# Second aggregation of a two-layer graph network: four segments of sorted edges in place of three

**Trace summary.** The page is one execution under the profiler, slowest core; times in us unless marked ns, Lnnn a source line. Parts: engine busy times, 40 slices in busy tenths (PEclk is TensorE's granted clock), DMA queues, the critical chain, the costliest instruction groups (busy, mean ns, idle before and its releaser), DMA issues. The chain is left out here.

```text
span 3173.8 us, 48091 instructions
## 1 busy us (share of the span) xinstructions
PE 2465.9 (78%) x11859; PEld 1946.8 (61%) x11860; DVE 1419.1 (45%) x3574; ACT 965.7 (30%) x2337; POOL 1829.1 (58%) x1901
## 2 busy tenths in 40 slices
PE   0555665666666499999997946489976999999998
PEld 0334444544444366666655946486655888888897
DVE  6322224988863234444435946484661222222222
ACT  4766333333333234444441000003541111111122
POOL 4777777777777777777777777730454222222222
PEclk9877877788889789999998977798988999999999
DMA  6333334333333312222225735353554444444464
GB/s 217 100 104 106 104 106 129 106 104 106 104 106 104 91 64 74 76 84 69 66 74 156 207 98 168 120 145 111 202 168 136 117 102 118 104 117 111 109 181 134
DMA packets 217912, 372.73 MB, mean 117 GB/s; under 512 B 48901, under 2 KB 146542, under 8 KB 216815
## 3 DMA queue, kind: packets, MB, share of 16 engines
q0 software_dynamic: 82928, 157.51, 18.9%
q1 hardware_dynamic: 77100, 154.03, 14.4%
q10 hardware_dynamic: 57812, 60.35, 6.6%
HBM read 290.03 MB, written 81.71 MB: 117 GB/s over the span
## 5 line engine op out<-in xcount | busy, mean ns | idle before, releaser
L899 POOL DMA_INDIRECT sorted_edges<-arena x768 | 743.7, 968 | 244.2 <-issue 237.8
L338 POOL DMA_INDIRECT arena<-xn_rows,arena x784 | 741.3, 945 | 247.3 <-issue 228.2
L668 PE MATMUL psum<-arena 128*128 x1984 | 598.2, 464 | 350.3 <-ACT arena L403 324.4
L668 PEld LDWEIGHTS psum<-arena 128*128 128x128 f32 x1984 | 446.7, 232 | 501.8 <-issue 426.1
L403 ACT ACTIVATE arena<-arena 128x256 f32<-128x256 f32 x784 | 333.9, 496 | 557.3 <-DMA arena<-xn_rows,arena 557.3
L1172 PE MATMUL psum<-arena,acc 128*65 128x128 f32 x2720 | 313.2, 277 | 137.8 <-DVE arena L1325 69.6
L1172 PEld LDWEIGHTS psum<-arena,acc 128*65 128x65 f32 x2720 | 299.9, 139 | 151.4 <-DVE arena L1325 76.1
L1325 DVE SCALAR_TENSOR_TENSOR arena<-psum,acc 128x512 f32<-128x512 f32 x340 | 252.5, 744 | 140.8 <-DMA acc<-sorted_edges 121.2
L1746 PE MATMUL psum<-xr 128*128 128x256 f32 x1344 | 298.5, 380 | 1.0 <-DVE xr L1954 1.0
L1757 PE MATMUL psum<-arena,xr 128*128 x1344 | 297.0, 379 | 0.0
L570 DVE TENSOR_TENSOR acc<-acc,psum 128x256 f32 x248 | 103.5, 417 | 395.2 <-PE psum L668 395.0
(11 more groups left out here) (302 smaller groups left out, 3232.2 us busy)
## 6 DMA issues: line engine op xcount, KB each, us to landing
xr<-in_f_W_dram SPq DMA_DIRECT2D x63, 1024.0 KB, 5.0
acc<-sorted_edges ACTq DMA_DIRECT2D x340, 132.0 KB
arena<-in_attr_dram SPq DMA_DIRECT2D x28, 924.0 KB
arena<-xn_rows,arena POOLq DMA_INDIRECT x784, 2.7
sorted_edges<-arena POOLq DMA_INDIRECT x784
arena<-hidden_parts SPq DMA_DIRECT2D x7, 1792.0 KB, 8.4
arena<-dispatched SPq DMA_DIRECT2D x42, 265.0 KB, 2.7
arena<-in_f_W_dram SPq DMA_DIRECT2D x8, 1024.0 KB, 9.9
```

The source lines that it names most:

```text
L338: pool.indirect_dma_start(out=rows[:, c, :], out_offset=None, in_=xn_d, in_offset=bass.IndirectOffsetOnAxis(ap=idx[:, c:c + 1], axis=0)).t ...
L668: last = nc.tensor.matmul(psum[:, bank(u), 0:D], hot[:, u, c, :], rows[:, ds(slots[k] + c, 1), :].squeeze(1), start=c == 0, stop=c == RUN - 1)
L899: pool.indirect_dma_start(out=edges_d, out_offset=bass.IndirectOffsetOnAxis(ap=pos_i[:, c:c + 1], axis=0), in_=stage[:, q % 2, c % SC, :], ...
```

**Old kernel.**

- median of 3 runs: 3187.64 us (3178.63 to 3187.69)
- the profiled execution: 3175.5 us, span 3173.8 us
- TensorE busy: 2465.9 us (78%)
- GpSimd busy: 1829.1 us (58%)
- VectorE busy: 1419.1 us (45%)
- gathers of the first aggregation (L338): 784, 945 ns each
- scatters of the attribute rows (L351, L899): 784, some 969 ns each
- one-hots of the second aggregation (L1325): 340, 744 ns each

**Reference program.**

```python
def l0_gnn(x, src, dst, w):                     # first aggregation
    msgs = w[:, None] * x[src]
    x_neigh = segment_sum(msgs, dst, 6250)
    out = x @ w_self.T + x_neigh @ w_neigh.T
    return out / maximum(norm(out, axis=1), 1e-12)

def l1_gnn(x, src, edge_attr, u, batch):        # second aggregation
    sums = segment_sum(edge_attr, src, 6250)
    counts = segment_sum(ones(100000), src, 6250)
    agg = sums / maximum(counts, 1.0)[:, None]
    h = relu(concat([x, agg, u[batch]], axis=1) @ W1 + b1)
    return h @ W2 + b2

x = x + l0_gnn(layernorm(x), src, dst, edge_weight)
x = x + l0_ffn(layernorm(x))                    # shared + 4 experts, top 2
x = x + l1_gnn(layernorm(x), src, edge_attr_64, ...)
x = x + l1_ffn(layernorm(x))                    # 8 experts, top 2
```

**Change tried.** The columns are cut into four segments instead of three. The tables that go with a segment (counts by source tile, item table, scan of the ranks) are made four times, and the items in all become 388 instead of 340. The iterations of the second aggregation that wait for a segment begin at 0, 11, 16 and 20 of 24; before they began at 0, 10 and 16 of 21.

```diff
-SEGMENTS = ((0, 448), (448, 672), (672, NC))
+SEGMENTS = ((0, 532), (532, 688), (688, 744), (744, NC))
 ITEMS4 = tuple((c1 - c0) // RUN + NT - 1 for c0, c1 in SEGMENTS)
 NL = sum(ITEMS4)
 ITS4 = NL // STEP4
```

**Effect.** The kernel needs nearly the same time, 0.27% more.

| | before | changed |
|---|---|---|
| median of 19 runs each | 3185.49 us | 3195.13 us |
| lowest to highest | 3176.24 to 3188.64 us | 3172.51 to 3198.54 us |
| ratio | | 1.0027, 95% interval 1.0015 to 1.004 |
| the profiled execution, span | 3173.8 us | 3172.5 us |

The change costs 9.6 us by the medians, between 5 and 13 us by the interval. The two profiled executions do not show it: the changed one happens to be among the shortest of its kernel. So the two traces are read for where waits came and went, and not for their spans.

What follows compares the result with a forecast made beforehand. GpSimd's gathers were taken to pace the first part, VectorE's items and scatter landings the second aggregation. About 6.6 us gained and 6 to 7 us lost cancel, giving 3187.5 us, range 3176 to 3194.

Steps and rivals of the forecast that it cites:

- gain: End of second aggregation: the remaining 132 items run through to about 2143 us where 2150 stood, about 6.6 us earlier.
- price: Stop of first aggregation: a fourth item table with count products adds about 7 us, delaying gathers and scatters 6 to 7 us.
- gain and price cancel: Whole kernel: 6.6 us gained in the second aggregation offset 6 to 7 us lost in the first; within 0.3%, chance 0.75.
- the gathers had no slack: First aggregation: GpSimd, at most seven runs ahead, had its gather at 546.22 us released by TensorE just as due.
- segments 3 and 4 would open in time: Second aggregation: the third opens at 2020 us and the fourth at 2072, both before they are needed.
- The strongest counter-case: Later restart holds gathers again during rank work while short segments 3 and 4 each wait for their landing; 3199 us.
- the fourth scan and count lie on engines with room: The extra scan piece per rank and fourth source count were claimed to lie on engines with room; no size given.

**Why the prediction was wrong, point by point.**

**The main cause of the outcome.** The changed kernel is 9.6 us slower (ratio 1.0027, interval 1.0015 to 1.004), for the larger part because the fourth item table is made inside a stop of the first aggregation whose slack three tables had already used up. While VectorE makes tables, TensorE stands; GpSimd's gathers run ahead by seven slots and then stand too, and the scatters and all that follows begin later by as much. The gather behind the stop stood for 10.93 and 7.79 us in two profiles of the changed kernel, against 0.34 and 1.90 in two of the kernel before. With only a fourth table added to the old three segments it stood for 9.40 us and the kernel was slower by a ratio of 1.0034; with the changed segments and that one table made later it stood for 2.20 us and the median fell from 3192.34 to 3182.64 us on the same chip. The same table costs 8 to 10 us in one place and nothing that shows in another.

**What was forecast.** 3187.5 us, no change that counts: a gain of 6.6 us at the end of the second aggregation, and a price of 6 to 7 us for the fourth table. Range 3176 to 3194 us; the measured median, 3195.13, lies 1.1 us above it. A change of at most 0.3% had a chance of 0.75, and the ratio is 1.0027; but it has a sign that is clear of noise, and the forecast was none.

**The step that failed** is "gain and price cancel". The price was taken too small (6 to 7 us; the gather stood 8.2 us longer, and the median moved by 7.7 us with the table added alone and by 9.7 with it moved away) and the gain too large (6.6 us; the traces show 5.5). These two misses make 2.8 us. The rest, 4 to 7 us by the medians, belongs to no term of the forecast, and its cause is open; see the sum below.

**That the gathers had no slack** was right, and was the reading that mattered. But it was read from the wrong line, and that it came out is partly luck. It rested on the gather at 546.22 us, which had its usual gap of 0.30 us, ended by a TensorE product and not by issue. Such lines also stand where no gather is about to be held: the kernel before has another at 628.70 us, and behind the stop no other gather stood in any of the seven profiles. The gather that really stood is three earlier. It began at 542.47 us with a gap of 0.34, 4.56 us after TensorE's restart at 537.91; in the six other profiles the same gather, which stood for 1.60 to 10.93 us, began 4.49 to 4.56 us after the restart. That fixed distance shows that it hung on the restart before the change too.

**The size of the price** was taken as one table (6.7 us) and its count products, about 7 us for the restart. The gather stood longer by 8.2 us, the mean of 10.93 and 7.79 less that of 0.34 and 1.90. The table was sized right: four tables stand 6.5 to 6.8 us apart. What was left out is the granted clock at the edge of the stop. The lines show TensorE at the last item before the stop and at its restart: the kernel before in its first and in its second profile, then the changed kernel in its second and in its first.

```profile
511.02 1.99 PE L668 MATMUL psum<-arena 128*128 x8 [3.04 <-ACT arena L403]
537.91 16.84 PE L668 MATMUL psum<-arena 128*128 x64 [2.15 <-issue]
```

```profile
513.45 3.61 PE L668 MATMUL psum<-arena 128*128 x8 [2.97 <-ACT arena L403]
542.05 16.74 PE L668 MATMUL psum<-arena 128*128 x64 [2.14 <-issue]
```

```profile
511.14 1.99 PE L668 MATMUL psum<-arena 128*128 x8 [2.94 <-ACT arena L403]
545.64 16.60 PE L668 MATMUL psum<-arena 128*128 x64 [2.10 <-issue]
```

```profile
512.40 3.77 PE L668 MATMUL psum<-arena 128*128 x8 [3.00 <-ACT arena L403]
549.98 16.93 PE L668 MATMUL psum<-arena 128*128 x64 [2.13 <-issue]
```

The last item took 1.99 us in one profile of each kernel and 3.61 and 3.77 in the other; in the changed kernel's first profile the granted clock was 0.50, the 1.2 GHz level, from 512 to 523 us, after TensorE had waited 3.00 us for ScalarE. In its second, TensorE waited 2.94 us there, and the granted clock was 1.00 from 508 to 514 us. So that part comes and goes by execution in both kernels, and like goes with like. With the short last item the gather stood 7.45 us longer (7.79 less 0.34), nearly the forecast. With the long one it stood 9.03 us longer (10.93 less 1.90): the eight count products took 3.65 us in all there, where six took 1.55 in the kernel before and eight 2.13 in the changed kernel's second profile.

**The gain** was somewhat smaller than the 6.6 us forecast. From the last scatter to the next stage it was 90.3 and 90.5 us before and 85.2 and 84.7 us after, 5.5 us less. That segments 3 and 4 would open in time, so that 212 items run through, came out: the second segment began at 1961.23 us and no one-hot waited for rows behind it. About 1 us of the miss is in the forecast's own sum: it let the items end at 2150 us before the change, where the last one-hot started at 2148.9. In the time of the kernel the gain isn't shown: with the table moved out of the stop, the changed kernel was 2.5 us faster than the kernel before by the medians, with an interval from 10 us faster to 5 us slower. Three old-style segments cut at 560 and 712 in place of 448 and 672 show the other half of the rule: 16 items fewer behind the last scatter made the tail 14.8 us shorter, and the kernel 11.4 us faster (ratio 0.9962).

**The sum.** Price 8.2 less gain 5.5 is 2.8 us slower by the traces (before rounding); the medians say 9.6 and 7.2 us. Some 4 to 7 us are thus not placed in a stage. The interval of the first comparison, 5 to 13 us, leaves the 2.8 out; that of the second, 2 to 15 us, does not, so the true rest may be smaller. The candidate is the stage behind the second aggregation, which took from 239.5 to 262.8 us in seven profiles, longer where the granted clock was lower: 239.5 us at 0.98 and 261.9 us at 0.84 for the same kernel. The forecast took it as unchanged without saying so. The two profiles of the changed kernel average 250.7 us there and the two of the kernel before 249.0, so they don't show a loss. The four profiles in which the second aggregation ended in 164 to 212 items with no pause over 4.1 us averaged 254.8 us there, the three that ended in 84 items 245.9. That fits a long unbroken stretch being followed by a lower clock, but one of the four had 0.98 and the shortest stage of all, so it is argued and not shown.

The Trainium skill ("TensorE: Matmul & The Clock Gate", section "HAM oscillation — how this bites in real kernels") says that matmuls which wait for transfers in between let the clock fall and start cold. The trace of the changed kernel agrees: from 1740 to 1760 us, where TensorE waits for the first segment and does nothing, the granted clock was 0.50, the 1.2 GHz level, and it was 0.81 over the next 20 us, in which the items begin. That does not bear on the candidate above, where TensorE was busy for 149 to 156 of 160 us; it stays open.

**The strongest counter-case** said that the later restart would hold the gathers a second time during the rank work. It did not: behind the long wait, every later gather kept a gap of 0.3 us. The forecast that the fourth scan and count lie on engines with room is supported too, since with both in place and only the table moved the loss was gone.

**What to carry to other kernels.**

When a producer runs ahead of a stop in its consumer, the stop is free up to the depth of the buffers and then costs its full excess: look for the instruction of the producer that keeps a fixed distance to the consumer's restart, compare it with when it was due, and count a longer stop one to one from there. A normal gap that happens to be ended by the consumer is not enough as a sign. A piece of work that delays only what comes much later (here a table for the second aggregation, read over 1,000 us on) belongs outside that stop; moved behind the next stretch of work, it cost nothing that could be measured. Before a gain is bought with more segments, try other cuts of the same number: two other boundaries shortened the tail nearly three times as much (14.8 us against 5.5) as the fourth segment did.

**What the runs showed of the hardware that was not expected.**

The same program on the same input differed by 26 us between executions (3172.51 to 3198.54 us), and one stage can account for most of it: between two profiles of this program it took 239.5 and 261.9 us, with a granted clock of 0.98 and 0.84. Of the first two profiles, the one with the shorter span was that of the slower kernel. A change worth 10 us of 3,200 is read from waits and from many timed runs, and not from two spans.

An indirect transfer of 128 rows held GpSimd for 945 to 948 ns as a gather and 968 to 970 as a scatter in the seven traces, with 0.3 us between two. The Trainium skill ("DMA: Bandwidth & Descriptors", section "SWDGE vs HWDGE vs iDMA") says that descriptors of transfers issued by GpSimd are computed in software on it. The traces agree as far as they go: 1,552 such transfers make 1,485 of GpSimd's 1,829 busy microseconds. A single wait of 10.93 us among them came with a last gather 11.9 us later (1063.1 against 1051.2 us) and a last scatter 12.8 us later.
